# Recommendation model, one core: singly fetched embedding rows written as two runs with a gap, and their tiles transposed by two matmuls

## The chip, the cores and the metric

The kernel runs on one core of a Trainium2 chip. The metric is the device time of one execution in microseconds. Before the change the median of three runs is 517.98 us (517.42 to 518.32).

## What is computed

A recommendation model scores 2048 samples. Each sample has 13 dense numbers and 26 indices, one for each of 26 embedding tables of 12500 rows of 128 float32 (512 B a row).

```python
h = relu(dense_x @ bw1 + bb1)                      # 2048 x 256
x_bottom = relu(h @ bw2 + bb2)                     # 2048 x 128
sparse_embs = emb_tables[field_idx, sparse_x]      # 2048 x 26 x 128
combined = concatenate([x_bottom[:, None, :], sparse_embs], axis=1)
interactions = einsum('bfd,bgd->bfg', combined, combined)
x_final = concatenate([x_bottom, interactions[:, rows, cols]], axis=-1)  # rows < cols
t = relu(x_final @ tw1 + tb1)                      # 128
t = relu(t @ tw2 + tb2)                            # 64
return sigmoid(t @ tw3 + tb3)
```

An index over 12499 is clipped to the last row of its table.

## The kernel before, in words

The samples are worked in 32 blocks of 64, two blocks to a pair, 16 pairs. A block needs 64 x 26 = 1664 embedding rows, that is 13 tiles of 128 rows (`GATHERS`). A tile arrives in SBUF with one embedding row on each partition, in `gathered` (two halves, one for the even and one for the odd blocks), and has to be transposed, so that the 128 numbers of an embedding lie on the partitions.

- POOL issues one indirect DMA per tile (`gather_block`, line 284), 400 in all. Before it overwrites a half it waits until the block that used the half is transposed (line 281).
- One tile of each odd block (tile 0, `DIRECT`), from the second pair on, and tile 9 of the last block (`END_TILE`) are not gathered by POOL. Their 128 rows are fetched singly, by plain DMAs of 512 B whose source address comes from a register, into `direct` (three slots: two that alternate, one for the end tile). SP issues 72 rows of such a tile (`direct_rows`, line 244), ACT 56 between its copies (`addresses` and `fetch`, line 357). Of the end tile SP issues 92 rows, 24 early and 68 last, and ACT 36, six in each of six pairs (`last_tile`, line 342).
- The addresses are computed by VectorE as a column (`direct_byte`) and turned into a row (`direct_at`, lines 231, 253, 413) by DMAs of 128 elements of 4 B into one partition. SP and ACT load up to 28 of them at a time into registers (lines 241, 350, 339).
- A turn is one tile of SP's: the loop of `direct_rows` calls it with the two halves in turn. From turn 2 on it waits first until tile 0 that used the half before is transposed (line 236).
- TensorE (PE) transposes each tile against the identity into `t_bank` (line 575; in the last block line 614), four tiles to a chunk. ACT copies a chunk into `vecs` (line 304; 312). PE multiplies four samples at a time with themselves into `p_wide` (line 590; 629). VectorE copies the 26 x 26 products that count into `dots` (line 485; in the last block 492, with ACT's line 327). Layer 1 contracts `dots` with the weights in seven matmuls (line 645; for the last pair 659), layers 2 and 3 follow (667, 672), and ACT takes the sigmoid (332).
- Order on PE is written out in `pair` and `last_pair`. In an odd block the chunk with tile 0 comes first, and it waits for the fetched tile:

```python
pe.wait_ge(s_direct_sp[half], 16 * SP_ROWS * fetched)
pe.wait_ge(s_direct_act[half], 16 * ACT_ROWS * fetched)
at = direct[:, half, :]
```

In the last block the order is chunk (0 to 3), (4 to 6), (7 to 9) with the end tile, and then tiles 10, 11 and 12 one by one, with the last products between them.

Of the kernel before, what the change touches and what calls it, by code (L numbers as in the profile page):

```python
# [8 lines left out]
U8 = mybir.dt.uint8  # L9
# [3 lines left out]
P = 128  # L13
# [5 lines left out]
BANK = 512  # L19
ROW_BYTES = 4 * P  # L20
DIRECT = 0
END_TILE = 9
SP_ROWS, SP_LOADS = 72, (24, 24, 24)
ACT_LOADS = (28, 28)
# [2 lines left out]


def dlrm_kernel(nc, index, first, square, pair_weights, emb, out):

# [4 lines left out]
    FIELDS, VOCAB, EMB = emb.shape  # L37
# [53 lines left out]
    with ExitStack() as ctx:  # L91
        def sb(name, shape, dt=F32):
            return ctx.enter_context(nc.sbuf_tensor(name, shape, dt))

        def pb(name, shape):
            return ctx.enter_context(nc.psum_tensor(name, shape, F32))
# [5 lines left out]
        ident = sb("ident", [P, P])  # L102
# [25 lines left out]
        direct_row = sb("direct_row", [P, TURNS])  # L128
        direct_byte = sb("direct_byte", [P, TURNS], I32)
        direct_at = sb("direct_at", [1, TURNS, P], I32)  # L130
        direct = sb("direct", [P, 3, EMB])
        gathered = sb("gathered", [P, 2, GATHERS, EMB])
        vecs = sb("vecs", [P, 2, BLOCK, QUAD])

# [6 lines left out]
        t_bank = [pb(f"t_bank{i}", [P, BANK]) for i in range(2)]  # L141
# [47 lines left out]
        table_bytes = emb.rearrange("f v d -> (f v d)").bitcast(U8)  # L189
# [31 lines left out]
        @block.sync  # L221
        def _(sp):
            sp.dma_start(index_sb[:, 0:HEAD], index[:, 0:HEAD]).then_inc(s_index0, 16)
            sp.dma_start(first_sb[:], first).then_inc(s_first, 16)
            sp.dma_start(square_sb[:], square).then_inc(s_square, 16)
            sp.dma_start(index_sb[:, HEAD:], index[:, HEAD:]).then_inc(s_index, 16)
            sp.dma_start(tw1_pair[:], pair_weights).then_inc(s_pair, 16)

            sp.wait_ge(s_direct_byte, 1)
            with nc.allow_non_contiguous_dma("a column of 128 addresses becomes a row"):  # L230
                sp.dma_start(direct_at[:, 0, :], direct_byte[:, 0:1]).then_inc(s_direct_first, 16)

            def direct_rows(turn, half, name, reuse=False, loads=SP_LOADS, r0=0):

                if reuse:
                    sp.wait_ge(s_trans, NT * (2 * turn - 1) + 1)
                    sp.nop(nofuse=True)
                for count in loads:
                    with ExitStack() as held:
                        regs = [held.enter_context(sp.register(f"{name}{half}_{r0 + k}")) for k in range(count)]  # L240
                        sp.load(regs, direct_at[:, bass.ds(turn, 1), r0:r0 + count].rearrange("a t p -> a (t p)"))
                        for k in range(count):
                            at = sp.snap(regs[k], donate=True, min_val=0, max_val=(FIELDS * VOCAB - 1) * ROW_BYTES)
                            sp.dma_start(direct[r0 + k:r0 + k + 1, half, :].bitcast(U8),
                                         table_bytes[bass.ds(at, ROW_BYTES)].rearrange("(a n) -> a n", a=1)
                                         ).then_inc(s_direct_sp[half], 16)
                    r0 += count

            sp.wait_ge(s_direct_first, 16)
            direct_rows(0, 1, "sp_first")  # L250
            with nc.allow_non_contiguous_dma("columns of 128 addresses become rows"):
                for t in range(TURNS // 2, TURNS):
                    sp.dma_start(direct_at[:, t, :], direct_byte[:, t:t + 1]).then_inc(s_direct_more, 16)
            sp.wait_ge(s_direct_at, 16 * (TURNS // 2 - 1))
            sp.wait_ge(s_direct_more, 16 * (TURNS // 2))
            direct_rows(1, 0, "sp_second")
            direct_rows(TURNS - 1, 2, "sp_early", False, EARLY_LOADS)
            with sp.Fori(1, PAIRS // 2 - 1) as u:
                direct_rows(2 * u, 1, "sp_loop", True)
                direct_rows(2 * u + 1, 0, "sp_loop", True)  # L260
            direct_rows(TURNS - 2, 1, "sp_last", True)
            direct_rows(TURNS - 1, 2, "sp_end", False, END_SP_LOADS, sum(EARLY_LOADS))

            most = SAMPLES - PAIR
            sp.wait_ge(s_prob, PAIRS - 1)
            sp.dma_start(out_row[:, 0:most], prob[:, 0:most]).then_inc(s_out, 16)
            sp.wait_ge(s_prob, PAIRS)
            sp.dma_start(out_row[:, most:], prob[:, most:]).then_inc(s_out, 16)
            sp.wait_ge(s_out, 32)

        @block.gpsimd
        def _(pool):
# [20 lines left out]
            for i in range(1, PAIRS):  # L293
                gather_block(2 * i, 0, True)
                fetched = (DIRECT, END_TILE) if i == PAIRS - 1 else (DIRECT,)
                gather_block(2 * i + 1, 1, True, [k for k in range(GATHERS) if k not in fetched])

        @block.scalar
        def _(act):
# [35 lines left out]
            def last_tile(r0, count):  # L335

                with ExitStack() as held:
                    regs = [held.enter_context(act.register(f"last{r0 + k}")) for k in range(count)]
                    act.load(regs, direct_at[:, TURNS - 1, r0:r0 + count])  # L339
                    for k in range(count):  # L340
                        at = act.snap(regs[k], donate=True, min_val=0, max_val=(FIELDS * VOCAB - 1) * ROW_BYTES)
                        act.dma_start(direct[r0 + k:r0 + k + 1, 2, :].bitcast(U8),  # L342
                                      table_bytes[bass.ds(at, ROW_BYTES)].rearrange("(a n) -> a n", a=1)
                                      ).then_inc(s_direct_act[2], 16)

            def addresses(held, i, half, part):
# [7 lines left out]
            def fetch(half, some):  # L354

                for r, at in some:
                    act.dma_start(direct[r:r + 1, half, :].bitcast(U8),  # L357
                                  table_bytes[bass.ds(at, ROW_BYTES)].rearrange("(a n) -> a n", a=1)
                                  ).then_inc(s_direct_act[half], 16)

            def pair(i, half, first=False, more=None):
# [59 lines left out]
            for i in range(1, PAIRS - 1):  # L421
                at = END_SP_ROWS + END_ACT_ROWS * (i - END_ACT_FROM)
# [121 lines left out]
        def _(pe):  # L544
# [7 lines left out]
            def bottom_layer(i):  # L552
# [3 lines left out]
                                            start=(k == 0), stop=(k == KH - 1))  # L556
                last.then_inc(s_bot_sum, 1)

            def transposes(b, par, c, turn, first, chunks=t_chunks, half=None, fetched=0):


                if c >= 2:
                    pe.wait_ge(s_vecs, NT * b + c - 1)
                elif not first:
                    pe.wait_ge(s_vecs, NT * (b - 1) + c + NT - 1)
                k0, k1 = chunks[c]
                for k in range(k0, k1):
                    at = gathered[:, par, k, :]
                    if half is not None and k == DIRECT:
                        pe.wait_ge(s_direct_sp[half], 16 * SP_ROWS * fetched)  # L570
                        pe.wait_ge(s_direct_act[half], 16 * ACT_ROWS * fetched)
                        at = direct[:, half, :]
                    else:
                        pe.wait_ge(s_gather[par][k], 16 * (turn + 1))
                    last = nc.tensor.transpose(t_bank[c % 2][:, (k - k0) * P:(k - k0 + 1) * P], at, ident[:])  # L575
                last.then_inc(s_trans, 1)

            def products(b, par, m, first):
# [16 lines left out]
            def last_transposes(c):  # L595

                if c >= 2:
                    pe.wait_ge(s_vecs, NT * B_LAST + c - 1)
                else:
                    pe.wait_ge(s_vecs, NT * (B_LAST - 1) + c + NT - 1)  # L600
                k0, k1 = t_last[c]
                for k in range(k0, k1):
                    at = gathered[:, 1, k, :]
                    if k == DIRECT:
                        pe.wait_ge(s_direct_sp[1], 16 * SP_ROWS * (PAIRS // 2))
                        pe.wait_ge(s_direct_act[1], 16 * ACT_ROWS * (PAIRS // 2))
                        at = direct[:, 1, :]
                    elif k == END_TILE:
                        pe.wait_ge(s_direct_sp[2], 16 * END_SP_ROWS)
                        pe.wait_ge(s_direct_act[2], 16 * (P - END_SP_ROWS))  # L610
                        at = direct[:, 2, :]
                    else:
                        pe.wait_ge(s_gather[1][k], 16 * PAIRS)
                    last = nc.tensor.transpose(t_bank[c % 2][:, (k - k0) * P:(k - k0 + 1) * P], at, ident[:])
                last.then_inc(s_trans, 1)

            def last_products(c, m, g0, g1, end=False):
# [182 lines left out]
```

## Time and profile before

| | |
|---|---|
| median of three runs | 517.98 us |
| the profiled execution | 517.23 us |
| its span in the profile | 515.4 us |
| POOL busy | 378.3 us, 73%, 406 instructions |
| PE busy | 364.6 us, 71% |
| DVE busy | 281.4 us, 55% |
| ACT busy | 81.1 us, 16% |
| HBM read | 28.32 MB, 55 GB/s over the span |

The span is from the first instruction to the last; the execution's own time is 1.8 us longer. POOL's busy time is the issue of gathers; the time in which SP and ACT issue DMAs is not counted as busy on the page and is read from the timeline, where their queues are called SPq and ACTq. A chain of waits goes back from the last instruction to what released each step; a share in it is not a share of busy time.

### The profile page before, as it was taken

What the parts mean: (1) busy time and instruction counts of PE and PEld (TensorE: products, weight loads), DVE (VectorE), ACT (ScalarE), POOL (GpSimd) and SP (SyncE); (2) the same over time, 40 slices, a digit from 0 to 9 for tenths busy, and PEclk for the clock granted to TensorE, in tenths of its full rate; (3) what the DMA queues carried; (4) which work ended last, traced back from release to release, by engine and by line L of the source; (5) the groups of instructions that cost most, each with busy time, mean ns of one, the idle gap of its engine ahead of it and who ended that gap; (6) DMA issues with size and microseconds to landing.
All of it is one profiled execution on the core that took longest, in us unless ns stands there. A gap on an engine that the chain in (4) does not pass through costs nothing.

```text
span 515.4 us, 10371 instructions
## 1 busy us (share of the span) xinstructions
PE 364.6 (71%) x1888; PEld 300.9 (58%) x1888; DVE 281.4 (55%) x1129; ACT 81.1 (16%) x209; POOL 378.3 (73%) x406
## 2 busy tenths in 40 slices
PE   2667766758776678866688776578767787665875
PEld 1456655547665557754577565467645576554754
DVE  5156535566355664454755544663654655355674
ACT  1110110111101102021111101111111111101133
POOL 6777777777777777777777777777777777777770
PEclk9965867777577775776767777775876868678796
DMA  4222222222222222222222222222222222222220
GB/s 113 58 55 53 58 55 56 56 57 53 58 55 53 57 55 54 55 56 54 54 57 53 54 58 54 53 58 54 53 58 54 53 56 55 56 55 57 55 55 9
DMA packets 19841, 28.70 MB, mean 56 GB/s; under 512 B 10959, under 2 KB 13264, under 8 KB 19793
## 3 DMA queue, kind: packets, MB, share of 16 engines
q0 software_dynamic: 12800, 26.24, 20.3%
q1 hardware_dynamic: 4246, 1.67, 1.5%
q10 hardware_dynamic: 2760, 0.46, 0.5%
q14 instruction: 29, 0.24, 0.1%
q8 instruction: 6, 0.10, 0.1%
HBM read 28.32 MB, written 0.01 MB: 55 GB/s over the span
## 4 chain that ended last, share of the span: by engine, by line
POOL 49%; issue 19%; PE 17%; DMA 9%; ACTq 4%; ACT 1%; DVE 1%; POOLq 0%
POOL gathered L284 49%; PE p_wide L590 10%; DMA gathered<-in_emb,rows 9%; PE top_bank L645 4%; PE t_bank L575 2%; ACTq L357 2%; ACTq L350 1%; ACTq L342 1%; PE bottom_bank L659 1%; ACTq L339 0%; ACT dots L327 0%; ACT vecs L304 0%; PE top_bank L672 0%; POOLq L91 0%; DVE dots L524 0%
## 5 line engine op out<-in xcount | busy, mean ns | idle before, releaser
L284 POOL DMA_INDIRECT gathered<-in_emb,rows x400 | 377.6, 944 | 123.9 <-issue 117.5
L485 DVE COPY dots<-p_wide 26x56 f32<-26x56 f32 x988 | 241.6, 245 | 213.3 <-PE p_wide L590 195.4
L575 PE MATMUL t_bank<-ident,gathered 128*128 128x128 f32 x389 | 108.1, 350 | 125.9 <-DMA gathered<-in_emb,rows 111.4
L590 PE MATMUL p_wide<-vecs 128*128 128x104 f32 x992 | 189.3, 369 | 9.3 <-ACT vecs L304 9.0
L590 PEld LDWEIGHTS p_wide<-vecs 128*128 128x128 f32 x992 | 178.1, 278 | 22.0 <-issue 19.3
L575 PEld LDWEIGHTS t_bank<-ident,gathered 128*128 128x128 f32 x389 | 59.3, 168 | 166.0 <-DMA gathered<-in_emb,rows 136.7
L304 ACT COPY vecs<-t_bank 128x512 f32<-128x512 f32 (+3 forms) x155 | 67.2, 456 | 376.7 <-PE t_bank L575 284.3
L645 PE MATMUL top_bank<-dots,tw_pair 128*128 128x128 f32 x210 | 34.4, 330 | 0.0
L645 PEld LDWEIGHTS top_bank<-dots,tw_pair 128*128 128x128 f32 x210 | 33.5, 249 | 0.0
L548 PE MATMUL bottom_bank<-first_sb 13*128 (+1 forms) x64 | 12.3, 316 | 4.3 <-DMA first_sb<-in_first 4.3
L548 PEld LDWEIGHTS bottom_bank<-first_sb 13*128 13x128 f32 x64 | 9.1, 202 | 6.9 <-DMA first_sb<-in_first 4.3
L332 ACT ACTIVATE prob<-top_bank,square_sb 1x128 f32<-1x128 f32 x16 | 5.7, 358 | 38.4 <-issue 32.6
L555 PEld LDWEIGHTS bottom_bank<-hidden,square_sb 128*128 128x128 f32 x64 | 11.5, 232 | 0.2
L555 PE MATMUL bottom_bank<-hidden,square_sb 128*128 128x128 f32 x64 | 11.6, 311 | 0.0
L466 DVE TENSOR_SCALAR vecs<-bottom_bank,square_sb 128x128 f32<-128x128 f32 x16 | 6.9, 432 | 7.3 <-PE bottom_bank L555 6.8
L672 PE MATMUL top_bank<-top,square_sb 128*1 128x128 f32 x32 | 9.2, 387 | 0.8 <-DVE top L478 0.8
L460 DVE TENSOR_SCALAR hidden<-bottom_bank,square_sb 128x128 f32<-128x128 f32 x32 | 9.5, 334 | 0.3 <-PE bottom_bank L548 0.2
L639 PE MATMUL top_bank<-vecs,square_sb 128*128 128x128 f32 x30 | 9.1, 391 | 0.0
L667 PE MATMUL top_bank<-top,square_sb 128*64 128x128 f32 x32 | 7.0, 300 | 2.7 <-DVE top L472 2.5
L492 DVE COPY dots<-p_wide 26x28 f32<-26x28 f32 (+3 forms) x32 | 6.8, 213 | 3.4 <-PE p_wide L629 2.9
L478 DVE TENSOR_SCALAR top<-top_bank,square_sb 64x128 f32<-64x128 f32 x16 | 5.5, 343 | 1.3 <-PE top_bank L667 0.8
L667 PEld LDWEIGHTS top_bank<-top,square_sb 128*64 128x64 f32 x32 | 3.2, 139 | 4.7 <-issue 3.8
(38 smaller groups left out, 56.9 us busy)
## 6 DMA issues: line engine op xcount, KB each, us to landing
direct<-in_emb SPq DMA_DIRECT2D x1172, 0.5 KB
direct<-in_emb ACTq DMA_DIRECT2D x876, 0.5 KB
gathered<-in_emb,rows POOLq DMA_INDIRECT x400, 3.3
tw_pair<-in_pair_weights SPq DMA_DIRECT2D x1, 448.0 KB, 5.5
square_sb<-in_square SPq DMA_DIRECT2D x1, 227.5 KB, 3.1
index_sb<-in_index SPq DMA_DIRECT2D x1, 195.0 KB, 3.2
direct_at<-direct_byte SPq DMA_DIRECT2D x9, 0.5 KB, 5.7
first_sb<-in_first SPq DMA_DIRECT2D x1, 117.0 KB
```

Source lines behind the costliest of these rows:

```text
L284: nc.gpsimd.indirect_dma_start(gathered[:, par, k, :], None, table, bass.IndirectOffsetOnAxis(rows[:, b * GATHERS + k:b * GATHERS + k + 1] ...
L304: last = nc.scalar.copy(vecs[:, par, s:s + HALF, 1 + f0:1 + f1], t_bank[c % 2][:, lo:hi].rearrange("p (f s) -> p s f", s=HALF))
L357: act.dma_start(direct[r:r + 1, half, :].bitcast(U8), table_bytes[bass.ds(at, ROW_BYTES)].rearrange("(a n) -> a n", a=1)).then_inc(s_direc ...
L460: nc.vector.tensor_scalar(hidden[:, k, :], bottom_bank[:, k * PAIR:(k + 1) * PAIR], bb1_sb[:, k:k + 1], 0.0, ALU.add, ALU.max).then_inc(s_ ...
L485: last = nc.vector.tensor_copy(to, at)
L548: last = nc.tensor.matmul(bottom_bank[:, k * PAIR:(k + 1) * PAIR], bw1_sb[:, k * P:(k + 1) * P], xT_sb[:, bass.ds(i * PAIR, PAIR)], start= ...
L555: last = nc.tensor.matmul(bottom_bank[:, 0:PAIR], bw2_sb[:, k, :], hidden[:, k, :], start=(k == 0), stop=(k == KH - 1))
L575: last = nc.tensor.transpose(t_bank[c % 2][:, (k - k0) * P:(k - k0 + 1) * P], at, ident[:])
L590: last = nc.tensor.matmul(p_wide[m][:, cols:cols + QUADS * FIELDS], four.rearrange("p j f -> p (j f)"), four[:, :, 1:VECS], start=True, st ...
L645: last = nc.tensor.matmul(top1_bank[:, 0:PAIR], tw1_pair[:, g, :], dots[:, pd, g, :], start=False, stop=(g == RUN - 1))
L667: nc.tensor.matmul(top23_bank[0:TOP2, 0:PAIR], tw2_sb, top1[:], start=True, stop=True).then_inc(s_top2_sum, 1)
L672: nc.tensor.matmul(top23_bank[0:1, 0:PAIR], tw3_sb, top2[:], start=True, stop=True).then_inc(s_top3_sum, 1)
```

## The change

Each slot of `direct` becomes two parts of 64 numbers with a gap of two (8 B) after each. A row is fetched as two runs of 256 B, on the source side end to end, on the destination side with the gap between them. A fetched tile, which is now not one stretch of 128 numbers, is transposed by two matmuls with the identity, each of which takes 64 columns of the tile to 64 partitions of `t_bank`; gathered tiles are transposed as before.

```diff
 DIRECT = 0
+PARTS, GAP = 2, 2
 END_TILE = 9
...
-        direct = sb("direct", [P, 3, EMB])
+        direct = sb("direct", [P, 3, PARTS, EMB // PARTS + GAP])
...
-                            sp.dma_start(direct[r0 + k:r0 + k + 1, half, :].bitcast(U8),
-                                         table_bytes[bass.ds(at, ROW_BYTES)].rearrange("(a n) -> a n", a=1)
+                            sp.dma_start(direct[r0 + k:r0 + k + 1, half, :, 0:EMB // PARTS].bitcast(U8),
+                                         table_bytes[bass.ds(at, ROW_BYTES)].rearrange("(b n) -> b n", b=PARTS)
                                          ).then_inc(s_direct_sp[half], 16)
...
+            def transpose(to, at):
+                if len(at.shape) == 2:
+                    return nc.tensor.transpose(to, at, ident[:])
+                n = EMB // PARTS
+                for b in range(PARTS):
+                    last = nc.tensor.matmul(to[n * b:n * (b + 1), :], at[:, b, 0:n], ident[:], start=True, stop=True)
+                return last
...
-                        at = direct[:, half, :]
+                        at = direct[:, half]
                     else:
                         pe.wait_ge(s_gather[par][k], 16 * (turn + 1))
-                    last = nc.tensor.transpose(t_bank[c % 2][:, (k - k0) * P:(k - k0 + 1) * P], at, ident[:])
+                    last = transpose(t_bank[c % 2][:, (k - k0) * P:(k - k0 + 1) * P], at)
```

ACT's two places (`last_tile`, `fetch`) and the last block's transposes are changed in the same way.

No instruction changes its place. On SP, from the first column of addresses to the second turn, the kernel before lists (a row of addresses is loaded, then 24 rows are fetched):

```order
L231 DMA direct_at<-direct_byte 1x128x1
L241 TENSOR_LOAD direct_at
L244 DMA direct<-in_emb 1x512 x24
L241 TENSOR_LOAD direct_at
L244 DMA direct<-in_emb 1x512 x24
L241 TENSOR_LOAD direct_at
L244 DMA direct<-in_emb 1x512 x24
L253 DMA direct_at<-direct_byte 1x128x1 x8
```

The changed kernel lists in the same place:

```order
L233 DMA direct_at<-direct_byte 1x128x1
L243 TENSOR_LOAD direct_at
L246 DMA direct<-in_emb 1x2x256 x24
L243 TENSOR_LOAD direct_at
L246 DMA direct<-in_emb 1x2x256 x24
L243 TENSOR_LOAD direct_at
L246 DMA direct<-in_emb 1x2x256 x24
L255 DMA direct_at<-direct_byte 1x128x1 x8
```

The number of DMAs is the same; each now counts two runs of 256 B inside one partition, the form that the columns of addresses have with 128 runs of 4 B.

On PE, at the odd block of the first pair that uses a fetched tile, the kernel before lists (`dots` and `tw_pair` belong to layer 1, `p_wide` to the products):

```order
L645 MATMUL top_bank<-dots,tw_pair 128x128 x7
L575 MATMUL t_bank<-ident,gathered 128x128
L575 MATMUL t_bank<-ident,direct 128x128
L575 MATMUL t_bank<-ident,gathered 128x128 x3
L590 MATMUL p_wide<-vecs 128x104 x8
```

and the changed kernel:

```order
L655 MATMUL top_bank<-dots,tw_pair 128x128 x7
L563 MATMUL t_bank<-ident,gathered 128x128
L566 MATMUL t_bank<-ident,direct 64x128 x2
L563 MATMUL t_bank<-ident,gathered 128x128 x3
L600 MATMUL p_wide<-vecs 128x104 x8
```

One transpose has become two matmuls with 64 output partitions each, in the same place behind the same waits.

## Rows read from the trace of the kernel before

**Rows 1.** The page: span, busy shares, DMA queues, the chain that ended last.

```profile
span 515.4 us, 10371 instructions
...
PE 364.6 (71%) x1888; PEld 300.9 (58%) x1888; DVE 281.4 (55%) x1129; ACT 81.1 (16%) x209; POOL 378.3 (73%) x406
...
q1 hardware_dynamic: 4246, 1.67, 1.5%
...
POOL 49%; issue 19%; PE 17%; DMA 9%; ACTq 4%; ACT 1%; DVE 1%; POOLq 0%
```

**Rows 2.** Line 284: durations in ns (min/median/max), then idle time before it, by releaser.

```profile
L284 POOL DMA_INDIRECT gathered<-in_emb,rows x400: 940/944/1097, 3.6 to 502.0; - x134
...
  issue: 117.5, 385
  PE t_bank L575: 4.3, 14
```

**Rows 3.** Timeline of SP: start us, us, engine line, count; last two: turns 2 and 3.

```profile
12.06 27.36 SPq L244 DMA_DIRECT2D direct<-in_emb  x72
39.47 5.01 SPq L253 DMA_DIRECT2D direct_at<-direct_byte  x8
49.19 440.17 SPq L244 DMA_DIRECT2D direct<-in_emb  x1100
...
88.28 26.94 SPq L244 DMA_DIRECT2D direct<-in_emb  x72
...
117.21 26.89 SPq L244 DMA_DIRECT2D direct<-in_emb  x72
```

**Rows 4.** SP's own waits: waiter, releaser, total us, times, longest us.

```profile
SPq L237 <- PE t_bank L575: 0.9, 1, 0.9
SPq L91 <- DMA probabilities<-prob: 0.8, 1, 0.8
```

**Rows 5.** Lines 244, 357, 241: the issue of a row and the load of addresses, ns.

```profile
L244 SPq DMA_DIRECT2D direct<-in_emb x1172: 224/225/362, 12.1 to 489.1; - x196
...
L357 ACTq DMA_DIRECT2D direct<-in_emb x840: 213/214/506, 14.6 to 477.8; - x168
...
L241 SPq TENSOR_LOAD <-direct_at x49: 1452/1588/1733, 10.4 to 481.5; - x49
```

**Rows 6.** Other DMAs that SP issues: lines 223 to 227, 253 and 266, ns.

```profile
L223 SPq DMA_DIRECT2D index_sb<-in_index x1: 418/418/418, 0.7 to 0.7; - x1
...
L224 SPq DMA_DIRECT2D first_sb<-in_first x1: 412/412/412, 1.2 to 1.2; - x1
...
L225 SPq DMA_DIRECT2D square_sb<-in_square x1: 357/357/357, 1.7 to 1.7; - x1
...
L226 SPq DMA_DIRECT2D index_sb<-in_index x1: 432/432/432, 2.1 to 2.1; - x1
...
L227 SPq DMA_DIRECT2D tw_pair<-in_pair_weights x1: 427/427/427, 2.6 to 2.6; - x1
...
L253 SPq DMA_DIRECT2D direct_at<-direct_byte x8: 497/601/605, 39.5 to 43.9; - x8
...
L266 SPq DMA_DIRECT2D probabilities<-prob x1: 244/244/244, 499.5 to 499.5; - x1
```

**Rows 7.** Timeline of PE: turn 2's fetched tile; layer 2 of the last pair.

```profile
122.03 0.27 PE L575 MATMUL t_bank<-ident,direct 128*128 128x128 f32 x1
...
511.83 0.66 PE L667 MATMUL top_bank<-top,square_sb 128*64 128x128 f32 x2 [0.54 <-DVE top L472]
```

**Rows 8.** Timeline of the end, from tile 9's transpose on.

```profile
500.96 0.27 PE L614 MATMUL t_bank<-ident,direct 128*128 128x128 f32 x1
...
502.00 0.95 POOL L284 DMA_INDIRECT gathered<-in_emb,rows  x1 [0.30 <-issue]
```

**Rows 9.** Timeline of ACT: one group of fetches and the copy behind it.

```profile
209.77 3.39 ACTq L357 DMA_DIRECT2D direct<-in_emb  x11
216.62 0.29 ACT L304 COPY vecs<-t_bank 128x128 f32<-128x128 f32 x1 [6.29 <-PE t_bank L575]
```

More of the change, by code:

```diff
@@ L341, in last_tile @@
                         at = act.snap(regs[k], donate=True, min_val=0, max_val=(FIELDS * VOCAB - 1) * ROW_BYTES)
-                        act.dma_start(direct[r0 + k:r0 + k + 1, 2, :].bitcast(U8),
-                                      table_bytes[bass.ds(at, ROW_BYTES)].rearrange("(a n) -> a n", a=1)
+                        act.dma_start(direct[r0 + k:r0 + k + 1, 2, :, 0:EMB // PARTS].bitcast(U8),
+                                      table_bytes[bass.ds(at, ROW_BYTES)].rearrange("(b n) -> b n", b=PARTS)
                                       ).then_inc(s_direct_act[2], 16)
@@ L356, in fetch @@
                 for r, at in some:
-                    act.dma_start(direct[r:r + 1, half, :].bitcast(U8),
-                                  table_bytes[bass.ds(at, ROW_BYTES)].rearrange("(a n) -> a n", a=1)
+                    act.dma_start(direct[r:r + 1, half, :, 0:EMB // PARTS].bitcast(U8),
+                                  table_bytes[bass.ds(at, ROW_BYTES)].rearrange("(b n) -> b n", b=PARTS)
                                   ).then_inc(s_direct_act[half], 16)
@@ L606, in last_transposes @@
                         pe.wait_ge(s_direct_act[1], 16 * ACT_ROWS * (PAIRS // 2))
-                        at = direct[:, 1, :]
+                        at = direct[:, 1]
                     elif k == END_TILE:
@@ L610, in last_transposes @@
                         pe.wait_ge(s_direct_act[2], 16 * (P - END_SP_ROWS))
-                        at = direct[:, 2, :]
+                        at = direct[:, 2]
                     else:
                         pe.wait_ge(s_gather[1][k], 16 * PAIRS)
-                    last = nc.tensor.transpose(t_bank[c % 2][:, (k - k0) * P:(k - k0 + 1) * P], at, ident[:])
+                    last = transpose(t_bank[c % 2][:, (k - k0) * P:(k - k0 + 1) * P], at)
                 last.then_inc(s_trans, 1)
```

## The prediction

> **What bounds the kernel now.** I began with the page's busy shares and its chain of waits [rows 1]. POOL's line 284, the issue of the 400 indirect gathers, holds 49% of the chain, "issue" another 19%. The gathers have a hard pace: each takes 944 ns of POOL, and what ends the idle time before 385 of them is POOL's own issue, 117.5 us in all, about 0.30 us each [rows 2]. The wait of POOL for PE, with which a buffer is given back, shows 4.3 us in 14 places, and that is the same 0.3 us: POOL never really waits for PE. The last gather starts at 502.00 us [rows 8]; the first starts at 3.6, so the pace is (502.00 - 3.6) / 399 = 1.249 us, without a hole. PE (71%) and DVE (55%) follow the landings. A pair of blocks costs POOL 25 gathers, 25 x 1.249 = 31.2 us.
>
> The 26th tile of a pair is the one that is fetched row by row, 72 rows on SP and 56 on ACT. The next view is therefore SP's timeline [rows 3]. It issues 72 rows from 12.06 us on, then eight columns of addresses, and then 1100 rows without a pause from 49.19 to 489.36 us. SP's own waits say the same [rows 4]: once it is in its loop, the wait for a free half of `direct` ended late only once, by 0.9 us. So **SP is never ahead of its work; it is nearly as full as POOL**. A turn of 72 rows takes 26.94 us from first to last issue, and the next turn's first row starts 28.93 us after this one's [rows 3], of which about 1.6 us is each of three loads of addresses [rows 5]; POOL's pair is 31.2 us. The kernel does not feel SP because SP's tiles come early, but how early is small at the end: the last row is issued at 489.4, its landing takes some 0.8 us (the wait for a 512 B output row, [rows 4]), and PE transposes that tile, tile 9, at 500.96 us [rows 8]. The margin is 500.96 - 490.2, about 10.8 us, over 1172 rows.
>
> **The change, part by part.** *The issue of a row.* The number, order and place of the row fetches stay; their form changes from one run to two runs on both sides. A row's issue takes 225 ns on SP and 214 on ACT [rows 5], and a pitch of 26.94 / 72, some 0.37 us with the loads in it. All 1172 issues on SP stand in one line, so a price of d ns more per issue makes SP's last issue 1.172 x d us later. No row before has this form, so I bound d.
>
> Below: the fetch of 13 partitions cost 412 ns where one run cost 225, so twelve more pieces cost 187, or 16 ns a piece if each is charged alike [rows 6]; nothing in the trace makes two pieces cheaper than one, so the floor is 0. A run that is 15 times longer (the output of 7680 B) cost 244, so bytes cost nearly nothing. Above: the transfers whose runs lie one after another inside a partition are the columns of addresses that become rows (128 runs in one partition): 497 ns for the cheapest and 601 for the median of eight [rows 6]. Charged whole to two runs, d would be 601 - 225 = 376. But these have 128 pieces, and the five plain loads with their pieces on 13 or 128 partitions cost 357 to 432, mean 409. What is left for the form itself, runs inside a partition instead of partitions, is 497 - 409 = 88 ns or 601 - 409 = 192 ns. With the 16 for the second piece, d is 104 or 208. The changed fetch has the form of the address columns and the size of the single row; I take **d = 104**, from the cheapest one, since the others stand back to back with 128 pieces each, and two pieces leave less behind them.
>
> The Trainium skill speaks for the low end: by "DMA: Bandwidth & Descriptors", section "Why a DMA increments its semaphore by 16 and not by 1", a transfer runs on the largest number of DMA engines up to 16 that divides the slowest dimension of both sides, here two, and each posts its own increment. If a second engine were all that is paid, the sum would be the 525 us of the first rival below and not the 628 us that the rows of address columns give.
>
> *SP's end.* 1172 x 104 ns = 121.9 us. The 0.9 us wait in the loop goes, since SP is then far behind. SP's last issue moves from 489.4 to 489.4 + 121.9 - 0.9 = 610.4 us.
>
> *Who waits.* PE's transposes stand in program order; the two waits ahead of the fetched tile stop all later transposes and products, then ACT's copies, and, with a buffer not given back, POOL. The slack in the middle is small as well: the tile of turn 2 has its last row issued at 115.2 us [rows 3] and is used at 122.0 us [rows 7]. A turn would now take 28.93 + 72 x 0.104 = 36.4 us against 31.2, so from turn 2 on every pair waits for SP, and POOL gets holes of about 5 us a pair at the wait for its buffer. That adds nothing to the sum: SP's line alone sets the end.
>
> *The tail.* From the transpose of tile 9 at 500.96 to the end of the span at 515.4 are 14.4 us [rows 8]. Everything in it stands behind that tile in program order: copies, products, DVE's copies, layer 1, 2 and 3. The last gathers, which pace a part of it now, would have landed long before; DVE's copies and the 14 matmuls of layer 1 remain, so I keep the 14.4.
>
> *Two matmuls for a transpose.* A fetched tile now takes two matmuls of 64 columns, each recorded as two passes. The nearest row is layer 2, 64 columns: two records in 0.66 us with nothing beside them [rows 7], so at most 1.3 us a tile against 0.27 [rows 8]. Over 16 tiles that is at most 17 us on PE, whose idle time is 150 us of the span [rows 1]; only the last tile lies on the path, with 0 to 1.0 us. The four records follow each other, so that they overlap in part: I take +0.6.
>
> *ACT.* 62 rows in a pair with an end-tile part, at a pitch of about 0.308 (11 in 3.39 us, [rows 9]), plus two address loads of 1.9 us and one of 1.2. At +104 ns this is 62 x 0.412 + 5.0 = 30.5 us, under SP's 36.4. Its share of the rows is thus in time, if ACT's copies are not held up much by PE.
>
> *DMA.* SP's queue, which has most of the rows, holds 1.5% of the DMA engines' time [rows 1]; twice that hides.
>
> **Sum.** 489.4 + 121.9 - 0.9 + 0.8 (landing) + 14.4 + 0.6 = 626.2 us of span, and with the 1.8 us that the profiled execution has outside its span (517.23 - 515.4) **628 us**. The profiled execution lies 0.75 us under the median of the runs, 517.98, which is within rounding here. In general: time = 506 + 1.172 x d, once that is over today's 517.2; so the change costs nothing up to d = 9.6 ns.
>
> **Rivals.**
> 1. *Only the second piece is paid* (d = 16). SP ends 18.8 us later, which eats the 10.8 us of margin: 506 + 18.8 = 525 us. For it: every plain transfer's price follows its number of pieces and hardly its bytes. Against: the address columns cost more than plain loads with as many pieces.
> 2. *Not slower*: d under 9.6 ns, because the sequencer treats the row as one transfer, be it one or two runs (on the source side the two runs lie end to end), or because the change gives one run after all. Then POOL's 400 gathers at 1.249 us set the end as now: 517 to 518 us, PE's added 0.6 us at the end included. The program of the changed kernel lists two runs of 256 B per fetch, which speaks against the latter.
> 3. *ACT's line decides.* If ACT's issues and PE's replies to its copies do not overlap (I estimate 9 us of waiting in a pair, from three groups with some 3 us between the end of the fetches, 213.2, and the next copy, 216.6 [rows 9]), a pair takes 30.5 + 9 = 39.5 us, 3.1 more than SP's; over 13 pairs 40 us: about 668 us. Against: PE, which that copy waits for, is itself waiting for gathers now, and these would be early. It decides where 62 rows of ACT and its waits pass 72 rows of SP.
> 4. *The whole price of the address columns*: d from 208 to 376, 750 to 947 us. For it: the 601 ns is the median of eight. Against: two runs are not 128.
> 5. *Faster*: it would need POOL's pace or the tail to shorten, and the change touches neither.
>
> **How the numbers follow.** A difference of 0.2%, 1 us, is about what a measurement of this kernel can tell from none. The price of the form on SP's line, 560 to 750 us, gets 0.47 and is the likeliest; ACT's line 0.08, in the same range; only the second piece, 518.5 to 560 us, 0.20; no change 0.11; over 750 us 0.12; faster 0.02. Slower is 0.47 + 0.08 + 0.20 + 0.12 = 0.87. The range is 517 to 750 us: it leaves out the 0.12 above, the 0.02 below and about half of no change, some 0.19.
>
> **What would show it.** Right: a single fetch on SP takes about 330 ns instead of 225 and its 1172 issues end near 610 us; PE's longest waits name the DMA of `direct`; POOL waits for PE some 5 us a pair; the two matmuls of 64 columns appear for 16 tiles at under 1.3 us a tile. The step that fails if the time is under 530 us is the price of the form; if POOL's gathers still stand at 1.249 us without a hole, SP's line was not the bound. If SP's issues end well before the last tile's transpose, ACT or PE decides. A time over 750 us means that an issue costs more than 433 ns.

## The result: 972.9 us, 1.88 times the time before

The changed kernel takes 972.88 us in the median of six runs (968.8 to 974.7), the kernel before 518.01 us; the ratio is 1.8771 with a 95% interval of 1.8726 to 1.8815. I had forecast slower, 628 us, within 517 to 750. The direction was right and the size far off. The experiments with four runs, with sixteen, over two partitions with runs inside, with SP alone, with ACT alone and with two DMAs were executed once each; the six executions of the changed kernel lie within 0.6% of each other.

The page of the changed kernel (busy shares, then DMA queues as packets, MB, share, then the chain that ended last, by engine and by line):

```profile
span 970.8 us, 10467 instructions
PE 396.3 (41%) x1936; PEld 346.3 (36%) x1936; DVE 281.4 (29%) x1129; ACT 78.4 (8%) x209; POOL 378.2 (39%) x406
...
q1 hardware_dynamic: 6590, 1.68, 0.8%
q10 hardware_dynamic: 4512, 0.46, 0.3%
...
SPq 78%; issue 13%; ACTq 6%; PE 2%; DMA 1%; DVE 1%; ACT 0%
```

POOL's busy time is what it was (378.2 us), so the gathers cost no more; their share fell because the span grew. Where POOL held 49% of the chain [rows 1], SP's queue now holds 78%. The timeline of SP (start us, us, engine line, count) answers to [rows 3]:

```profile
10.92 59.95 SPq L246 DMA_DIRECT2D direct<-in_emb  x72
70.92 5.03 SPq L255 DMA_DIRECT2D direct_at<-direct_byte  x8
79.11 875.88 SPq L246 DMA_DIRECT2D direct<-in_emb  x1100
```

The 1100 rows that took 440.17 us take 875.88 us, again without a pause, and the eight columns of addresses take what they took. SP issues its last row at 955.0 us; before it was 489.4. The difference, 465.6 us, is the whole growth of the span, 455.4 us, and the 10 us of margin that SP had. The issue itself (ns, minimum, median, maximum) answers to [rows 5]:

```profile
L246 SPq DMA_DIRECT2D direct<-in_emb x1172: 2/572/954, 10.9 to 954.4; - x196
...
L359 ACTq DMA_DIRECT2D direct<-in_emb x840: 3/648/1377, 13.2 to 871.5; - x168
...
L566 PE MATMUL t_bank<-ident,direct x64: 273/422/477, 93.2 to 956.4; 128*64 128x128 f32 x64
```

From 225 to 572 ns on SP, from 214 to 648 ns on ACT, in the median. (The minima of 2 and 3 ns are single records that are cut short; the medians and the length of the whole line do not hang on them.) And the waits (who, for whom, total us, times, longest) show who stands behind SP now:

```profile
POOL gathered L286 <- PE t_bank L563: 364.0, 28, 22.3
PE t_bank L566 <- DMA direct<-in_emb: 259.3, 12, 42.2
```

POOL, which never waited before [rows 2], waits 364 us for PE to give buffers back, and PE waits for the fetched tile.

### The profile page after: what moved, and what is told of

Same layout as the page of the kernel before. It is cut to its first block, busy times and chain, and to the rows that moved or that the text cites. A ratio compares the mean times of both kernels' runs of the same rounds, so it can differ in the third digit from the quotient of the medians.

```text
span 970.8 us, 10467 instructions
## 1 busy us (share of the span) xinstructions
PE 396.3 (41%) x1936; PEld 346.3 (36%) x1936; DVE 281.4 (29%) x1129; ACT 78.4 (8%) x209; POOL 378.2 (39%) x406
## 3 DMA queue, kind: packets, MB, share of 16 engines
q1 hardware_dynamic: 6590, 1.68, 0.8%
## 4 chain that ended last, share of the span: by engine, by line
SPq 78%; issue 13%; ACTq 6%; PE 2%; DMA 1%; DVE 1%; ACT 0%
SPq L246 69%; SPq L243 9%; ACTq L359 5%; DMA direct_at<-direct_byte 1%; SPq L255 0%; DVE dots L494 0%; ACTq L352 0%; PE p_wide L600 0%; PE bottom_bank L669 0%; PE t_bank L563 0%; ACT vecs L306 0%; PE p_wide L639 0%; DMA direct<-in_emb 0%; PE t_bank L566 0%; PE bottom_bank L550 0%
## 5 line engine op out<-in xcount | busy, mean ns | idle before, releaser
L600 PE MATMUL p_wide<-vecs 128*128 128x104 f32 x992 | 218.8, 410 | 157.2 <-ACT vecs L306 63.7
L600 PEld LDWEIGHTS p_wide<-vecs 128*128 128x128 f32 x992 | 206.9, 317 | 174.0 <-issue 103.3
L566 PE MATMUL t_bank<-ident,direct 128*64 128x128 f32 x64 | 10.9, 437 | 299.7 <-DMA direct<-in_emb 259.3
L563 PE MATMUL t_bank<-ident,gathered 128*128 128x128 f32 x400 | 93.2, 362 | 67.3 <-ACT vecs L306 56.2
L566 PEld LDWEIGHTS t_bank<-ident,direct 128*64 128x64 f32 x64 | 4.7, 200 | 303.6 <-issue 258.5
L563 PEld LDWEIGHTS t_bank<-ident,gathered 128*128 128x128 f32 x400 | 64.5, 189 | 83.7 <-issue 49.0
L655 PE MATMUL top_bank<-dots,tw_pair 128*128 128x128 f32 x210 | 36.4, 343 | 0.7 <-DVE dots L487 0.7
L655 PEld LDWEIGHTS top_bank<-dots,tw_pair 128*128 128x128 f32 x210 | 35.7, 263 | 0.9 <-DVE dots L487 0.9
L649 PEld LDWEIGHTS top_bank<-vecs,square_sb 128*128 128x128 f32 x30 | 7.5, 307 | 9.2 <-issue 9.2
```

What stands on the lines that cost most here:

```text
L563: return nc.tensor.transpose(to, at, ident[:])
L600: last = nc.tensor.matmul(p_wide[m][:, cols:cols + QUADS * FIELDS], four.rearrange("p j f -> p (j f)"), four[:, :, 1:VECS], start=True, st ...
L649: nc.tensor.matmul(top1_bank[:, 0:PAIR], tw1_dense, vecs[:, :, :, 0], start=True, stop=False)
L655: last = nc.tensor.matmul(top1_bank[:, 0:PAIR], tw1_pair[:, g, :], dots[:, pd, g, :], start=False, stop=(g == RUN - 1))
```

## The experiments

Two theories and two side questions. **Theory F**: the form has a price. A DMA that counts runs inside a partition costs its issuing queue a fixed amount, however many runs there are. **Rival P**: the second piece, or the second DMA engine that it brings, costs. Beside them: do the two matmuls cost anything, and does SP's line alone make the time, or ACT's too?

**Only the matmuls** (e_gap0). Without the gap the two runs join, and the program lists one run of 512 B again.

```diff
-PARTS, GAP = 2, 2
+PARTS, GAP = 2, 0
```

> The changed kernel with a gap of 0: the two runs of a row then lie end to end on both sides and the program lists one run of 512 B per fetch again, while the two matmuls per fetched tile stay. Theory F (the form of the fetch, runs counted inside a partition, has a price of some 340 ns per issue, and nothing else in the change costs): a single fetch takes 225 ns again, 517.5 to 519 us. Rival M (the two matmuls of 64 columns cost something on the path): 522 us or more.

Measured: 517.6 us, ratio to the kernel before 1.0 (0.9985 to 1.0015). The fetches and the fetched tiles' matmuls in its trace:

```profile
L246 SPq DMA_DIRECT2D direct<-in_emb x1172: 224/225/320, 10.4 to 489.8; - x196
...
L566 PE MATMUL t_bank<-ident,direct x64: 272/298/325, 58.4 to 501.2; 128*64 128x128 f32 x64
```

All 64 matmul records are there and the time is that of before. The matmuls are hidden; the whole loss hangs on 8 B of gap.

**Two pieces over two partitions** (e_twopart). The gap is 0 here. Each fetch writes its second half row to the next partition; `two(r)` names two partitions, so that the 128 fetches of two half rows each fill a tile exactly once.

```diff
-direct[r0 + k:r0 + k + 1, half, :, 0:EMB // PARTS].bitcast(U8)
+direct[r0 + k:r0 + k + 2, half, k % 2, :].bitcast(U8)
...
-direct[r:r + 1, half, :, 0:EMB // PARTS].bitcast(U8)
+direct[two(r), half, r % 2, :].bitcast(U8)
```

> Each fetch writes its two runs of 256 B to two partitions, not to two places of one partition; one transpose per fetched tile; data of the fetched tiles lands in other places than the transposes read it from. Two pieces on two DMA engines as in the changed kernel, but counted over partitions. Theory F (price of the form): the issue takes 225 to 260 ns, 518 to 547 us. Rival P (price of a second piece or second DMA engine): the issue takes about 560 ns, 950 to 980 us.

Measured: 521.09 us, ratio 1.0074 (1.0046 to 1.0101): under 1% slower, and clear of noise. SP's issue and its line of 1100 rows, and the tile that ends last:

```profile
L249 SPq DMA_DIRECT2D direct<-in_emb x1172: 236/237/694, 11.4 to 504.1; - x196
...
49.12 455.21 SPq L249 DMA_DIRECT2D direct<-in_emb  x1100
...
505.33 0.48 PE L567 MATMUL t_bank<-ident,direct 128*128 128x128 f32 x1 [4.20 <-DMA direct<-in_emb]
```

The second piece costs 12 ns on SP (ACT: 243 against 214). SP's queue has the same 6590 packets as the changed kernel's, against 4246 with one run: 2344 more, two for each of 1172 fetches, one of data and one increment. The Trainium skill's rule, "DMA: Bandwidth & Descriptors", section "Why a DMA increments its semaphore by 16 and not by 1", that a transfer runs on the largest number of DMA engines, up to 16, that divides the slowest dimension of both sides, and that each posts its own increment, agrees with these packets. With the same packets an issue takes 237 ns here and 572 in the changed kernel, so P falls.

The source is named by the same text as in the changed kernel, as two runs of 256 B end to end; what differs is only where the second run lands. So it is not the split of the source that costs, but a second run inside the same partition of the destination.

The experiment also tests the sum: with d = 12 the prediction's formula, 506 + 1.172 x d, gives 520 us, and 521.1 was measured; tile 9 makes PE wait 4.2 us.

**More runs in one partition** (e_parts4, e_parts16). The fetched slots have four parts of 128 B, or sixteen of 32 B, each with a gap.

```diff
-PARTS, GAP = 2, 2
+PARTS, GAP = 4, 2
...
-                if len(at.shape) == 2:
-                    return nc.tensor.transpose(to, at, ident[:])
-                n = EMB // PARTS
-                for b in range(PARTS):
-                    last = nc.tensor.matmul(to[n * b:n * (b + 1), :], at[:, b, 0:n], ident[:], start=True, stop=True)
-                return last
+                if len(at.shape) == 3:
+                    at = at.rearrange("p b n -> p (b n)")[:, 0:EMB]
+                return nc.tensor.transpose(to, at, ident[:])
```

> Four runs of 128 B with gaps in one partition, one transpose per fetched tile that reads the first 128 numbers of the padded slot, gaps included (the slots are zeroed once at the start). Theory F: the price is that of the form, once: an issue of 560 to 620 ns, 960 to 1020 us. Rival P (each further piece costs what the second did, 337 ns): 225 + 3 x 337 = 1236 ns, about 1690 us.

> Sixteen runs of 32 B with gaps in one partition, read as in the run with four. Theory F: an issue of 560 to 650 ns, as the columns of addresses with 128 runs show (601 ns), 960 to 1060 us. Rival P: 5.3 us an issue, over 6000 us. Between them: 16 ns for each further piece gives 562 + 14 x 16 = 786 ns, about 1230 us.

Measured: 976.47 us with four runs, 869.29 us with sixteen. SP's issue, first with four:

```profile
L247 SPq DMA_DIRECT2D direct<-in_emb x1172: 3/588/907, 9.9 to 958.3; - x196
```

and with sixteen:

```profile
L247 SPq DMA_DIRECT2D direct<-in_emb x1172: 506/539/1648, 10.0 to 851.1; - x196
...
L360 ACTq DMA_DIRECT2D direct<-in_emb x840: 529/542/1613, 13.3 to 773.4; - x168
```

These medians are taken mostly while both queues issue, which itself costs time, as is shown further down. Late in the kernel SP issues alone; first four runs (880 to 958 us), then sixteen (780 to 851 us):

```profile
L247 SPq DMA_DIRECT2D direct<-in_emb x105: 576/577/621, 879.6 to 957.7; - x105
...
L247 SPq DMA_DIRECT2D direct<-in_emb x102: 506/538/1334, 780.0 to 850.5; - x102
```

Two runs alone cost 562 ns (shown with the run where SP alone has two), four 577, sixteen 538, and the columns of addresses with 128 runs 601 [rows 6]: the price hardly depends on the number. P would have given 1690 and over 6000 us and is out. F missed at sixteen, which I expected no faster than 960 us and which came out cheaper than two.

**Runs inside, over two partitions** (e_dims3). Four pieces: two runs of 128 B in each of two partitions. The gap is 0 here too, and the edit is shown against the experiment with two partitions (e_twopart).

```diff
-direct[r0 + k:r0 + k + 2, half, k % 2, :].bitcast(U8)
+direct[r0 + k:r0 + k + 2, half, :, k % 2 * 32:k % 2 * 32 + 32].bitcast(U8)
```

> Each fetch writes two runs of 128 B, with a gap between them, in each of two partitions; data of the fetched tiles lands in other places than the transposes read it from. Four pieces as in the run with four runs in one partition. Theory F, taken as 'runs counted inside a partition cost, whatever else is counted': an issue of 560 to 650 ns, 950 to 1000 us. Rival F1 (the price comes where all runs lie in one partition and the split over engines has to be found inside it): about 240 ns, 518 to 540 us.

Measured: 991.55 us, the issue on SP:

```profile
L249 SPq DMA_DIRECT2D direct<-in_emb x1172: 5/612/872, 9.9 to 973.7; - x196
```

So it does not matter that all runs lie in one partition. As soon as runs are counted inside a partition, the issue costs some 540 to 610 ns; where only partitions are counted, it costs 237. The runs here start at steps of 256 B, without the odd 8 B, so the address at which a run starts is not the cause either; nor is a run's length, as fetches of one run of 256 B, half of them behind the gap, cost 225 ns (the run with two DMAs below).

**SP alone and ACT alone with two runs** (e_sp_two, e_act_two). One of the queues fetches a row as one run again; e_sp_two:

```diff
-act.dma_start(direct[r:r + 1, half, :, 0:EMB // PARTS].bitcast(U8),
-              table_bytes[bass.ds(at, ROW_BYTES)].rearrange("(b n) -> b n", b=PARTS)
+act.dma_start(direct[r:r + 1, half].rearrange("p b n -> p (b n)")[:, 0:EMB].bitcast(U8),
+              table_bytes[bass.ds(at, ROW_BYTES)].rearrange("(a n) -> a n", a=1)
```

> SP fetches its rows as two runs, ACT its rows as one run of 512 B; one transpose per fetched tile that reads the first 128 numbers of the padded slot, gaps included (slots zeroed once). Theory Q (SP's line alone sets the end; when ACT issues cheap fetches SP's issue stays at the 562 ns that it shows where ACT does not issue, pitch some 660): 506 + 1.172 x 340 = 905 us, 895 to 915. Rival: the slower issues in the changed kernel (631 ns where ACT issues) come from SP itself: 965 to 980 us.

> ACT fetches its rows as two runs, SP as one run; one transpose per fetched tile as in the run where SP alone has two runs. Theory Q1 (ACT's issues stand in line with its copies, so ACT becomes the bound by itself): 62 rows at a pitch of 0.69 us, 5 us of address loads and 4 to 9 us of waiting for PE make 45 to 57 us a pair, 700 to 860 us. Rival (ACT's line hides as in the kernel before): 517 to 525 us.

Measured: 908.3 us with SP alone, 728.66 us with ACT alone. The first:

```profile
L247 SPq DMA_DIRECT2D direct<-in_emb x1172: 562/562/727, 11.1 to 890.4; - x196
...
71.39 819.58 SPq L247 DMA_DIRECT2D direct<-in_emb  x1100
```

With cheap fetches on ACT nearly every SP issue takes 562 ns, and the time is close to the 905 us of the formula. In the changed kernel itself SP's issues show the same two levels: late, when ACT has issued all its rows, and early, when both queues issue (the same line in the stretches from 890 to 925 and from 88 to 96 us):

```profile
L246 SPq DMA_DIRECT2D direct<-in_emb x47: 562/562/607, 889.7 to 924.4; - x47
...
L246 SPq DMA_DIRECT2D direct<-in_emb x12: 562/626/672, 87.6 to 96.0; - x12
```

**Two queues that both issue two runs slow each other**: by some 60 ns an issue on SP, and all in all 972.9 - 908.3 = 65 us. SP's line shows the same: its last row is issued at 955.0 us in the changed kernel and at 891.0 here. A queue with one-run fetches is slowed as well when the other has two: ACT's take 298 ns in the median here, against 214 before.

```profile
L360 ACTq DMA_DIRECT2D direct<-in_emb x840: 213/298/730, 13.3 to 802.1; - x168
```

With sixteen runs there is no such loss: SP's issues between 88 and 96 us, where both queues issue, take the 539 ns that they take alone.

```profile
L247 SPq DMA_DIRECT2D direct<-in_emb x13: 538/539/564, 88.1 to 95.7; - x13
```

The second run, ACT alone (issue, waits, chain that ended last):

```profile
L360 ACTq DMA_DIRECT2D direct<-in_emb x840: 568/570/1264, 13.2 to 692.1; - x168
...
ACT vecs L307 <- issue: 514.7, 87, 8.3
POOL gathered L287 <- PE t_bank L567: 198.1, 27, 11.7
...
ACTq 81%; issue 11%; DVE 3%; ACT 3%; PE 2%
```

ACT's issues, in line with its copies, hold the copies up ("issue", 514.7 us), and PE's transposes and POOL's buffers with them; ACT's queue has 81% of the chain, and SP's queue is not in it. So ACT's line is a second bound of its own, only lower than SP's.

**Two DMAs instead of two runs** (e_twodma). Same layout, each half row a DMA of one run; PE's waits for the fetched tiles count twice as many.

```diff
+for b in range(PARTS):
-    sp.dma_start(direct[r0 + k:r0 + k + 1, half, :, 0:EMB // PARTS].bitcast(U8),
-                 table_bytes[bass.ds(at, ROW_BYTES)].rearrange("(b n) -> b n", b=PARTS)
+    sp.dma_start(direct[r0 + k:r0 + k + 1, half, b, 0:EMB // PARTS].bitcast(U8),
+                 table_bytes[bass.ds(at + b * (ROW_BYTES // PARTS), ROW_BYTES // PARTS)].rearrange("(a n) -> a n", a=1)
```

> The same layout with gap and the same two matmuls, but each row is fetched by two DMAs of one run of 256 B each instead of one DMA of two runs (twice as many issues and semaphore counts). Theory F: two cheap issues at a pitch of 318 ns and an addition of 30 to 60 ns for the second address make 0.67 to 0.70 us a row against 0.73 for the one DMA of two runs where both queues issue; SP ends earlier than in the changed kernel: 890 to 945 us. Rival (the number of pieces on the DMA engines costs, not the form of the issue): 973 us or more.

Measured: 997.8 us; I missed this one.

```profile
L247 SPq DMA_DIRECT2D direct<-in_emb x2344: 224/225/314, 11.9 to 980.5; - x196
...
77.34 903.36 SPq L247 DMA_DIRECT2D direct<-in_emb  x2200
...
299.84 6.32 SPq L247 DMA_DIRECT2D direct<-in_emb  x18
```

Each issue is the cheap one, 225 ns, as F says. But the pitch counts: nine rows take 6.32 us, 0.70 us a row, the upper end of what I allowed, and over the whole line, with the loads of addresses, it is 903.36 / 1100 = 0.82 us a row, against 0.80 with two runs. What makes up the pauses beyond the loads I have not separated. The time lies where the rival put it, but its reason does not hold: SP's queue moves the same 6590 packets as with two pieces over two partitions, which took 521.09 us. Two cheap DMAs are thus no way out: they cost as much as one of two runs.

**The margin** (e_early24, e_end68). Only some of SP's rows have two runs: the 24 early rows of the end tile, or its last 68.

```diff
+if name == "sp_end":
+    to, of = direct[r0 + k:r0 + k + 1, half, :, 0:EMB // PARTS], "(b n) -> b n"
+else:
+    to, of = direct[r0 + k:r0 + k + 1, half].rearrange("p b n -> p (b n)")[:, 0:EMB], "(a b n) -> a (b n)"
```

> Of all rows only the 24 that SP fetches early for the end tile have two runs; the rest of the kernel is that of one run, with one transpose per fetched tile (padded slots, zeroed once). SP's line gets 24 x 0.337 = 8.1 us longer. Theory of the margin (SP's line has 9.5 to 10.8 us to spare at the end of the kernel before, and nothing else costs): 516.5 to 518.5 us, no change. Rival (SP's line has no slack, each added us is paid): 525 to 526 us.

> Of all rows only the last 68 that SP fetches for the end tile have two runs; the rest as in the run with 24 rows. SP's line gets 68 x 0.337 = 22.9 us longer, of which the margin takes 10.8. Theory of the margin: 506 + 22.9 = 529 us, 526 to 531. Rivals: no slack, 540 us; SP's line off the path, 518 us.

Measured: 518.5 us with 24 rows, ratio 1.0002 (0.999 to 1.0014); 532.52 us with 68, ratio 1.0264 (1.0248 to 1.0279). SP's line in the first:

```profile
48.09 447.28 SPq L251 DMA_DIRECT2D direct<-in_emb  x1100
```

and in the second:

```profile
47.23 467.27 SPq L251 DMA_DIRECT2D direct<-in_emb  x1100
```

SP's line ends 6 us later in the first (495.4) and nothing is lost; it ends 25 us later in the second (514.5), and 14.1 us are lost (532.52 against 518.44 us for the kernel before beside it). The margin is there, and of the size that the trace before gave, about 11 us. The 532.5 lies 1.5 us above the range I had given, since SP's line grew a little more than 68 x 0.337 us.

## Why the prediction was wrong

- **The bound, and where the change would bite: right.** SP's line of 1172 issues becomes the bound, PE waits for the fetched tile, POOL for its buffers. The formula 506 + 1.172 x d holds at d = 12 (520 against 521.1 us) and, with the measured 337 ns, in the run where SP alone has two runs (901 against 908.3). The break-even point of about 10 ns, or 11 us of SP's line, is confirmed by the two runs on the margin.
- **The step that failed is d, "what is left for the form itself", 88 ns, with "the 16 for the second piece" 104.** I took the address columns, 497 to 601 ns, and subtracted the 409 ns of plain loads, as if these contained a price for 128 pieces that two runs would not pay. The runs show the reverse: d measures 337 ns (562 - 225), not 104. The price does not fall when the runs become fewer: 562 ns for two and 538 for sixteen where SP issues alone, 601 for 128. The unsubtracted row, 601, was the better estimate of a changed issue than any difference of rows. I had that as the fourth rival, with 0.12, and argued that "two runs are not 128", which is true of the pieces and does not touch the price.
- **A second term was missing.** I let SP's and ACT's lines run beside each other without cost, as the cheap fetches do before (225 ns whether ACT issues or not). With two runs on both they slow each other, 562 to about 626 ns on SP in the stretch shown, 65 us in the whole. This carries the result past even the 947 us of that rival.
- **The sum with the measured terms**: 506 + 1.172 x 337 = 901 us, 908.3 measured for that part, and 65 us for the collision make 973. The 65 us are the difference of two measured times, so this last step is no test of its own; that SP's line ends 64 us earlier (955.0 against 891.0) shows where they lie.
- **The second piece alone** (first rival) was over-estimated a little, 16 against 12 ns, and is at most 12 of the 337 ns. **No change** (second rival) is what the kernel does without the gap. **ACT's line** (third rival) is a bound of 729 us by itself, below SP's.
- **The tail and the two matmuls: right.** From tile 9's first matmul at 956.14 us to the end of the span are 14.7 us, where I had put 15.0; the matmul experiment shows no loss.

The timeline of the changed kernel's end:

```profile
956.14 0.70 PE L566 MATMUL t_bank<-ident,direct 128*64 128x128 f32 x4 [42.24 <-DMA direct<-in_emb]
...
959.61 4.21 DVE L494 COPY dots<-p_wide 26x28 f32<-26x28 f32 x20 [43.06 <-PE p_wide L639]
...
963.87 3.32 PE L669 MATMUL bottom_bank<-dots,tw_pair 128*128 128x128 f32 x14 [2.00 <-DVE dots L494]
```

Tile 9 kept PE waiting for 42 us while all else of the last block had landed; the four matmul records of the fetched tile take 0.70 us together, against 0.27 for the one transpose [rows 8].

What stays open: why a second run inside a partition of the destination has this price, why sixteen runs cost less than two, and why with sixteen the two queues do not slow each other.

## What to carry to other kernels

Where a queue issues many small DMAs, look at the shape that the program lists for each, not at its bytes: a run of 512 B in one partition, or one run for each of two partitions, cost SP 225 to 237 ns an issue here, while runs counted inside a partition cost some 540 to 610 without a second queue beside it, be they two or sixteen. Take the price of a new form from the row that has that form, whole; a difference of rows is an assumption about what the rest pays for. And before an issue is made dearer, add up the queue's line from its first issue to its last: 11 us of margin over 1172 issues is under 10 ns an issue.

## What the runs showed that I had not expected

- Sixteen runs of 32 B in a partition are issued faster than two of 256 B, 538 against 562 ns where SP issues alone, although SP's queue moves 39406 packets instead of 6590 (its packets and share from the page of that run):

```profile
q1 hardware_dynamic: 39406, 1.74, 2.7%
```

- Two queues slow each other in issuing two runs, 562 to about 626 ns on SP, and two runs on SP slow ACT's one-run fetches, 214 to 298 ns; with one run on both, SP's fetches take 225 ns whether ACT issues or not.
- A gap of 8 B, with the same bytes and the same number of DMAs, costs 455 us.
